# Another order of the opening on four engines, rotary tables on GpSimd, attention weights in four transfers each, and the fourth normalising moved by one place

## What was changed

Transfers: each group's projection weights and output weights come in four transfers, one per part, and each part of a later group is issued only when one more key and value projection of the group before is done. The first output weights go behind the last input rows.

```diff
-    sp.dma_start(wo_raw[:, :, :], wo[0]).then_inc(wo_in, 16)
     sp.dma_start(x_raw[:, FIRST:B, :, :], xt_b[:, FIRST:B, :, :]).then_inc(x_in[2], 16)
+    for h in range(REP):
+        sp.dma_start(wo_raw[:, h, :], wo[0, :, h, :]).then_inc(wo_in, 16)
     for g in range(1, HK):
         for n in range(len(W_PIECES)):
             sp.wait_ge(w_lo_done[n], g)
-        sp.dma_start(w_raw[:, :, :], wqkv[g]).then_inc(w_in, 16)
+        for k in range(NK):
+            sp.wait_ge(kv_projected, (g - 1) * B + k + 1)
+            sp.dma_start(w_raw[:, k, :], wqkv[g, :, k, :]).then_inc(w_in, 16)
         for n in range(len(WO_HALVES)):
             sp.wait_ge(wo_lo_done[n], g)
-        sp.dma_start(wo_raw[:, :, :], wo[g]).then_inc(wo_in, 16)
+        for h in range(REP):
+            sp.wait_ge(kv_projected, (g - 1) * B + NK + h + 1)
+            sp.dma_start(wo_raw[:, h, :], wo[g, :, h, :]).then_inc(wo_in, 16)
```

```diff
-            hold([(idx_ready, g + 1), (kc_turned, s if s >= FIRST else s - 1)])
+            hold([(idx_ready, g + 1), (kc_turned, s if s > FIRST else s - 1)])
...
+    def first_step():
+
+        gather_v(2, 2)
+        gather_k(3, 3, 0)
+        split_v(1, 1)
+        norms(3, 3)
+        table(1, 1, 0)
+        table(1, 1, 1)
+        table(0, 2, 0)
 
...
+    table(0, 1, 0)
+    table(0, 1, 1)
+    first_step()
+    for s in range(1, STEPS):
         step(s, s % B, s // B)
     pool.drain()
```

```diff
+    def first_projections():
+
+        high, low = xt_hi[:, 0], xt_lo[:, 0]
+        q_cols, kv_cols = slice(0, GQ), slice(GQ, GW)
+        kv = value_ps[:, 0:2 * D]
+        pe.wait_ge(xt_lo_done, 1)
+        for n in range(2):
+            pe.wait_ge(w_hi_done[n], 1)
+            for k in (2 * n, 2 * n + 1):
+                pe.matmul(proj_ps[:, :], high[:, k, :], w_hi[:, k, q_cols], start=k == 0, stop=False)
+                pe.matmul(proj_ps[:, :], low[:, k, :], w_hi[:, k, q_cols], start=False, stop=False)
+        for n in range(2):
+            pe.wait_ge(w_lo_done[n], 1)
+            for k in (2 * n, 2 * n + 1):
+                last = pe.matmul(proj_ps[:, :], high[:, k, :], w_lo[:, k, q_cols], start=False,
+                                 stop=k == NK - 1)
+        last.then_inc(q_chunks, Q_CALLS)
+        pe.wait_ge(w_hi_done[2], 1)
+        for k in range(NK):
+            pe.matmul(kv, high[:, k, :], w_hi[:, k, kv_cols], start=k == 0, stop=False)
+            pe.matmul(kv, low[:, k, :], w_hi[:, k, kv_cols], start=False, stop=False)
+        pe.wait_ge(w_lo_done[2], 1)
+        for k in range(NK):
+            last = pe.matmul(kv, high[:, k, :], w_lo[:, k, kv_cols], start=False, stop=k == NK - 1)
+        last.then_inc(kv_projected, 1)
+
...
-        for ks in ((0, 1), (2,), (3,)):
-            project_q(0, 0, 0, ks)
-        project_kv(0, 0, 0, range(NK))
-        for ks in ((0, 1), (2,), (3,)):
-            project_q(1, 1, 0, ks)
+        first_projections()
+        project_q(1, 1, 0, (0, 1))
+        project_q(1, 1, 0, (2,))
         turn_cached_k(0, 0)
+        project_q(1, 1, 0, (3,))
         turn_q(0, 0)
-        project_kv(1, 1, 0, range(NK))
+        project_kv(1, 1, 0, (0, 1))
         project_q(2, 2, 0, (0, 1))
+        project_kv(1, 1, 0, (2, 3))
         turn_new_k(0)
         project_q(2, 2, 0, (2,))
         project_q(2, 2, 0, (3,))
         scores(0, (0, 1))
-        project_kv(2, 2, 0, range(NK))
+        project_kv(2, 2, 0, (0,))
         scores(0, (2, 3))
         turn_cached_k(1, 1)
+        project_kv(2, 2, 0, (1,))
         turn_q(1, 1)
+        project_q(3, 3, 0, (0, 1))
+        project_q(3, 3, 0, (2,))
         turn_new_k(1)
+        project_kv(2, 2, 0, (2, 3))
+        project_q(3, 3, 0, (3,))
         scores(1, (0, 1))
         turn_probs(0, 0, 0)
-        scores(1, (2, 3))
...
+    def first_step():
+
+        turn_probs(0, 0, 1)
+        scores(1, (2,))
+        values(0, 0, 0)
+        turn_probs(0, 0, 2)
+        scores(1, (3,))
+        values(0, 0, 1)
+        turn_probs(0, 0, 3)
+        values(0, 0, 2)
+        turn_probs(0, 0, 4)
+        project_kv(3, 3, 0, (0, 1))
+        turn_cached_k(2, 2)
+        values(0, 0, 3)
+        project_kv(3, 3, 0, (2,))
+        values(0, 0, 4)
+        project_kv(3, 3, 0, (3,))
+        turn_q(2, 2)
+        turn_new_k(2)
+        project_o(0, 0, 0, (0, 1, 2))
+        scores(2, (0, 1))
+        project_o(0, 0, 0, (3,))
+        turn_probs(1, 1, 0)
+        scores(2, (2, 3))
 
     steps_ahead()
```

```diff
+    def sines_and_cosines():
+
+        act.wait_ge(setup_dve, SINES_READY)
+        act.wait_ge(setup_pool, SETUP_POOL)
+        act.activation(cosines, sines, ACT.Abs).then_inc(turned, 1)
+        act.wait_ge(turned, 1)
+        act.activation(sines, sines, ACT.Sin).then_inc(sines_done, 1)
+        act.activation(cosines, cosines, ACT.Sin, bias=half_pi[:, 0:1], scale=-1.0)\
+            .then_inc(sines_done, 1)
...
         split_x(0)
         for n in range(len(W_PIECES)):
             split_w(0, n)
+        sines_and_cosines()
         split_x(1)
-        act.wait_ge(setup_dve, SINES_READY)
-        act.activation(trig, trig, ACT.Sin).then_inc(sines_done, 1)
         copy_q(0)
+        copy_kv(0, 0)
+        hide_keys(0)
+        squares(0)
         split_x(2)
-        copy_kv(0, 0)
-        squares(0)
+        split_cached_k(0)
         copy_q(1)
-        split_cached_k(0)
+        split_x(3)
         split_q(0)
-        hide_keys(0)
+        signed_weights()
+        copy_kv(1, 1)
         split_new_k(0)
-        copy_kv(1, 1)
         squares(1)
-        split_x(3)
+        act.activation(warm[:, :], eps[:, 0:1], ACT.Exp)
+        copy_q(2)
+        split_wo(0, 0)
+        exps(0, 0, (0,))
+        split_cached_k(1)
+        exps(0, 0, (1, 2))
+        split_q(1)
+        exps(0, 0, (3,))
+        split_new_k(1)
+        split_v(0, 0)
         hide_keys(1)
-        exps(0, 0, (0,))
-        copy_q(2)
-        split_cached_k(1)
-        exps(0, 0, (1,))
-        split_q(1)
-        exps(0, 0, (2,))
-        split_new_k(1)
-        exps(0, 0, (3,))
         copy_kv(2, 2)
-        split_v(0, 0)
         squares(2)
         split_probs(0, 0, 0)
+        copy_q(3)
+        split_probs(0, 0, 1)
         exps(1, 1, (0,))
+
+    def first_step():
+
+        split_probs(0, 0, 2)
+        exps(1, 1, (1,))
+        split_x(4)
+        split_probs(0, 0, 3)
+        exps(1, 1, (2,))
+        split_probs(0, 0, 4)
+        exps(1, 1, (3,))
+        split_cached_k(2)
+        split_wo(0, 1)
+        split_o(0)
+        copy_kv(3, 3)
+        split_v(1, 1)
+        split_new_k(2)
+        split_q(2)
         hide_keys(2)
-        split_x(4)
+        squares(3)
         hide_keys(3)
+        split_probs(1, 1, 0)
+        exps(2, 2, (0,))
+        hide_keys(4)
+        split_x(5)
```

```diff
+        tables(0, (1,))
+        split_x(1)
+        tables(0, (0,))
         rotate_q(0, 0)
         add_q(0, 0)
-        tables(1, 0)
+        tables(1)
         split_x(2)
         split_cached_k(0)
+        rotate_k(0, 0)
         split_q(0)
-        rotate_k(0, 0)
+        rotate_q(1, 1)
         split_new_k(0)
-        rotate_q(1, 1)
+        split_x(3)
+        add_q(1, 1)
         maxima(0, 0, (0, 1))
-        add_q(1, 1)
+        rotate_q(2, 2)
         maxima(0, 0, (2, 3))
         split_cached_k(1)
         rotate_k(1, 1)
+        add_q(2, 2)
         split_q(1)
+        normalise(0, 0, (0,))
         split_new_k(1)
-        split_x(3)
-        normalise(0, 0, range(REP))
+        normalise(0, 0, (1, 2, 3))
         maxima(1, 1, (0, 1))
         split_probs(0, 0, 0)
-        rotate_q(2, 2)
-        maxima(1, 1, (2, 3))
-        add_q(2, 2)
-        tables(0, 1)
+
+    def first_step():
+
+        maxima(1, 1, (2,))
+        split_probs(0, 0, 1)
+        split_wo(0, 0)
+        split_probs(0, 0, 2)
+        maxima(1, 1, (3,))
+        split_x(4)
+        split_probs(0, 0, 3)
+        rotate_k(2, 2)
+        split_probs(0, 0, 4)
+        normalise(1, 1, (0, 1, 2))
+        split_cached_k(2)
+        split_o(0)
+        split_wo(0, 1)
+        split_new_k(2)
+        split_q(2)
+        normalise(1, 1, (3,))
+        maxima(2, 2, (0, 1))
+        rotate_q(3, 3)
+        split_probs(1, 1, 0)
+        add_up(0, 0)
+        maxima(2, 2, (2,))
+        add_q(3, 3)
+        maxima(2, 2, (3,))
...
-        normalise(s + 1, b1, range(REP))
+        normalise(s + 1, b1, (0, 1, 2))
         split_probs(s, b, 3)
+        normalise(s + 1, b1, (3,))
         split_probs(s, b, 4)
...
-    split_w(0, 0)
-    split_w(0, 1)
-
-    link(dve.scalar_tensor_tensor(cosines, sines, -1.0, sines, ALU.mult, ALU.min))
-    link(dve.tensor_scalar(cosines, cosines, 0.5 * PI, None, ALU.add))
     assert links[0] == SINES_READY
-    split_w(0, 2)
-    split_x(1)
-    tables(0, 0)
+    for n in range(len(W_PIECES)):
+        split_w(0, n)
     steps_ahead()
```

More of the change, by code:

```diff
@@ L73 @@
 FIRST = 3
-SINES_READY = 12
+SINES_READY = 10
 FILLED = 6
 HIDE = 2.0 ** 100
-SETUP_POOL = 3
+SETUP_POOL = 4
```

(58 more changed lines are left out.)

18 lines of the change are left out of this document (11 added, 7 removed).

## What the kernel has to compute

```python
q = einsum('bsd,ed->bse', x, Wq).reshape(bsz, seqlen, 32, 128)   # Wk, Wv: 8 heads
q = rmsnorm(q, q_norm_w); k = rmsnorm(k, k_norm_w)
pos = cache_seqlens[:, None] + arange(seqlen)[None, :]
q = rope(q, pos); k = rope(k, pos)            # t*cos and t*sin of pos*inv_freq
k_all = concatenate([k_cache[block_table], k]); v_all = concatenate([v_cache[block_table], v])
scores = einsum('bqhd,bkhd->bhqk', q, k_all) * SCALE      # masked by cache_seqlens
o = einsum('bhqk,bkhd->bqhd', softmax(scores), v_all)
return einsum('bse,de->bsd', o, Wo)
...
```

## The kernel as it stood

| | before |
|---|---|
| time, median of 3 | 1383.73 us |
| the profiled execution's own time | 1382.04 us |
| its span | 1380.2 us |
| TensorE matmul (PE) busy | 1359.4 us, 98% |
| VectorE (DVE), ScalarE (ACT), GpSimd (POOL) busy | 1229.9, 870.7, 781.9 us |
| chain that ended last | PE 83%, DVE 11%, ACT 3% |
| PE busy in 0 to 10, 10 to 20, 20 to 30 us | 8.22, 9.39, 9.10 us |
| PE busy in 30 to 40, 40 to 50, 50 to 60 us | 5.90, 8.90, 9.95 us |
| granted clock in 30 to 40 and 40 to 50 us | 0.89 and 0.94 (1.00 in every other stretch asked for) |
| PE busy in 60 to 80 us | 18.72 us of 20 |
| PE's wait for the low part of v of batch 1 (v_lo, from GpSimd) | 0.3 us, ended at 60.24 us |
| GpSimd busy in 20 to 60 us | 34.02 us of 40 |
| PE busy in 150 to 400 us | 249.03 us of 250 |

### Its profile

The page is one execution under the profiler, slowest core; times in us unless marked ns, Lnnn a source line. Parts: engine busy times, 40 slices in busy tenths (PEclk is TensorE's granted clock), DMA queues, the critical chain, the costliest instruction groups (busy, mean ns, idle before and its releaser), DMA issues.

```text
span 1380.2 us, 23374 instructions
## 1 busy us (share of the span) xinstructions
PE 1359.4 (98%) x8007; PEld 1184.0 (86%) x8007; DVE 1229.9 (89%) x2629; ACT 870.7 (63%) x2215; POOL 781.9 (57%) x816
## 2 busy tenths in 40 slices
PE   8899999999999999999999999999999999999998
PEld 6788888888888888888888888888888887888887
DVE  8999898989898989898989898999899987987782
ACT  6677676767676767676767676767777662223221
POOL 7866666666666666666666666666666610111111
PEclk9999999999999999999999999999999999999999
DMA  6111211121111111211111111111121321111212
GB/s 231 60 32 35 73 62 31 36 73 62 31 40 69 61 33 36 73 62 32 40 68 62 32 47 61 62 31 52 52 72 32 113 95 45 47 47 56 68 47 70
DMA packets 27410, 80.46 MB, mean 58 GB/s; under 512 B 9522, under 2 KB 10546, under 8 KB 23954
## 3 DMA queue, kind: packets, MB, share of 16 engines
q1 hardware_dynamic: 10898, 45.29, 9.3%
q0 software_dynamic: 16384, 33.59, 8.3%
HBM read 76.74 MB, written 2.10 MB: 57 GB/s over the span
## 4 chain that ended last, share of the span: by engine, by line
PE 83%; DVE 11%; ACT 3%; issue 1%; DVEq 0%; POOL 0%; DMA 0%; SPq 0%; ACTq 0%
PE proj_ps L110 9%; PE proj_ps L112 9%; PE proj_ps L111 9%; PE turn_ps L757 9%; PE value_ps L110 5%; PE score_ps L112 5%; PE score_ps L111 5%; PE score_ps L110 5%; PE value_ps L111 5%; PE value_ps L112 5%; PE gu_ps L110 2%; PE gu_ps L112 2%; PE gu_ps L111 2%; PE turn_ps L719 2%; ACT probs L1217 2%; PE turn_ps L726 2%
## 5 line engine op out<-in xcount | busy, mean ns | idle before, releaser
L548 POOL DMA_INDIRECT kg<-kc,idx x256 | 261.6, 1022 | 269.9 <-issue 253.8
L1217 ACT ACTIVATE probs<-probs,shift,rstd 128x640 f32<-128x640 f32 x256 | 234.4, 918 | 136.0 <-DVE shift L1612 136.0
L558 POOL DMA_INDIRECT vg<-vc,idx x256 | 252.3, 986 | 70.7 <-issue 70.7
L1648 DVE TENSOR_TENSOR pt_lo<-turn_ps,pt_hi 128x512 fp32r<-128x512 f32 x320 | 217.1, 686 | 42.7 <-ACT pt_hi L1223 41.0
L1223 ACT ACTIVATE pt_hi<-turn_ps 128x512 fp32r<-128x512 f32 x320 | 186.6, 593 | 83.8 <-PE turn_ps L757 83.5
L1623 DVE CUSTOM_DVE_ANT_0 probs<-score_ps,mask 128x640 f32<-128x640 f32 x256 | 206.7, 821 | 10.3 <-PE score_ps L112 8.8
L757 PE MATMUL turn_ps<-cst,probs 128*128 128x128 f32 x1280 | 192.1, 272 | 3.0 <-DVE probs L1641 2.1
L110 PE MATMUL proj_ps<-w_hi,xt_parts 128*128 128x256 f32 (+1 forms) x500 | 190.4, 381 | 0.6 <-issue 0.4
L757 PEld LDWEIGHTS turn_ps<-cst,probs 128*128 128x128 f32 x1280 | 157.6, 141 | 29.2 <-DVE probs L1641 3.4
L112 PE MATMUL proj_ps<-w_hi,xt_parts 128*128 128x256 f32 (+1 forms) x500 | 169.7, 339 | 0.0
L111 PE MATMUL proj_ps<-w_lo,xt_parts 128*128 128x256 f32 (+1 forms) x500 | 168.7, 337 | 0.0
(11 more groups left out here) (241 smaller groups left out, 3308.8 us busy)
## 6 DMA issues: line engine op xcount, KB each, us to landing
w_raw<-wqkv SPq DMA_DIRECT2D x7, 1536.0 KB
wo_raw<-wo SPq DMA_DIRECT2D x8, 1024.0 KB, 5.0
wa_sb<-wa SPq DMA_DIRECT2D x7, 1024.0 KB, 4.9
kg<-kc,idx POOLq DMA_INDIRECT x256, 2.6
vg<-vc,idx POOLq DMA_INDIRECT x256
wg_raw<-wg SPq DMA_DIRECT2D x2, 1376.0 KB, 6.1
wu_raw<-wu SPq DMA_DIRECT2D x1, 2752.0 KB, 10.4
wd_raw<-wd SPq DMA_DIRECT2D x1, 2560.0 KB, 12.5
```

The lines of the kernel that those rows point to most:

```text
L548: pool.indirect_dma_start(kg[:, b % 2, c, :], None, kc, bass.IndirectOffsetOnAxis(ap=idx[:, s // B % 2, b * NC + c:b * NC + c + 1], axis=0))\
L558: pool.indirect_dma_start(vg[:, b % 2, c, :], None, vc, bass.IndirectOffsetOnAxis(ap=idx[:, s // B % 2, b * NC + c:b * NC + c + 1], axis=0))\
L1217: act.activation(row, row, ACT.Exp, bias=shift[:, h:h + 1], scale=rstd[:, b % 2, h:h + 1], accum_out=sums[:, h:h + 1])\
L1648: dve.tensor_tensor(pt_lo[:, at, :], turn_ps[1 - j % 2][:, :], pt_hi[:, at, :].bitcast(F32), ALU.subtract).then_inc(p_lo_done[j], 1)
```

## Expected

TensorE was taken to bound the kernel, busy for 1359.4 of 1380.2 us. From 1383.7 us, 4.6 for the opening and 2.5 for the later steps were taken off, giving 1376.6 us, range 1371.5 to 1380.8.

## Measured

New time over old: 0.9972, so close to no change.

The kernel with the change takes 1379.94 us, the median of 9 runs (1378.03 to 1381.14), beside 1383.41 us (9 runs, 1381.82 to 1385.62) for the kernel before on the same chip. The ratio is 0.9972, 95% interval 0.9963 to 0.9981: faster by 3.5 us.

A forecast was written before the change was run, and what follows sets the result against it.

The forecast's parts named there:

- GpSimd as the floor of the opening: Opening: the low part of v of batch 1 on GpSimd, ending at 60.2 us, holds TensorE; 4.6 us counted as gained.
- Later steps: 110 to 1130 us, seven steps splitting the first weights: moving the fourth normalising behind a low part returns 2.5 us.
- The loads in four parts: Weight transfers in parts hide behind whole steps and no TensorE wait is on them: 0.
- The way to end slower that was foreseen: Opening: VectorE stands at batch 3's key rotation until GpSimd's table, some 1389 us; slower by over 0.2% had chance 0.07.

The follow-up runs named there:

- new opening alone: The changed kernel with the moved fourth normalising and the four-part loads of groups 1 to 7 taken back; 1379.78 us, ratio 0.9971.
- first trace: Profiled execution of the changed kernel in its first measurement (median 1379.94 us, ratio 0.9972); this execution took 1381.14 us.
- second trace: Profiled execution, 1379.51 us, of the changed kernel measured once more, word for word the same; median 1380.18 us, ratio 0.9979.

## Review

### Why the prediction was right or wrong

The forecast was 1376.6 us with a range of 1371.5 to 1380.8 and a chance of 0.80 for faster by over 0.2%. Measured were 1379.94 us, faster by 0.28%: right in direction and inside the range, but 3.3 us above the likeliest value. The gain forecast was 7.1 us, the gain measured 3.5.

**The main cause.** The kernel is faster because of its new opening, which lets VectorE, the engine that paced the opening before, get through its part earlier. The new opening alone gave a ratio of 0.9971 (interval 0.9959 to 0.9982; 1379.78 us against 1383.67, 3.9 us), the moved normalising alone 0.999 (0.9981 to 0.9999), the loads of the groups 1 to 7 in four parts alone 0.9998 (0.9989 to 1.0007).

**That VectorE paced it** rests on two things. The chain of work followed back from the end of the kernel before names no engine but VectorE from 32 us to 60.47 us, where it reaches the addition of the projected output that closes step 0 (started at 60.39 us). And the kernel before with unread products in TensorE's two longest waits had a granted clock of 1.00 instead of 0.59 in 38 to 42 us, yet the next wait for VectorE's low part of the probabilities grew from 0.96 to 2.38 us, and the product behind it started at 45.23 us instead of 45.27. That kernel took 1383.18 us against 1383.83, ratio 0.9997 (0.9988 to 1.0006). Its clock fell again behind the longer wait, for 3.4 us in 44 to 52 us, so it does not show that the clock is worth nothing later on. That the clock is not the gain shows in executions with a mean granted clock of 1.000: 1381.70 to 1382.45 us for the kernel before with the unread products (3 executions), 1378.03 to 1379.51 for the changed kernel (8).

**What VectorE gained** can be counted up to the start of the addition that closes step 0, at 60.39 us before and at 56.60 after, in an execution of 1379.51 us. VectorE's idle time up to there is the same, 5.91 and 5.77 us; its busy time is 3.65 us less. Some 1.9 us of that are operations: two on the cosine's argument (0.68 + 0.43 us) and four on the q table of batches 3 to 5 (0.45 + 0.34 + 0.38 + 0.35 us) are gone, 2.6 us in all, and one split of the inputs (0.7 us) now stands ahead of the addition and not behind it. The other 1.7 us are operations that took less time: the four normalisings of step 0, for one, took 3.35 us before and 0.55 + 1.54 after, where they end ahead of GpSimd's low part of v. That fewer operations fell on GpSimd's is the likely reason for the rest too; it was not tested. In five further traces of kernels with the new opening that addition came 3.42 to 4.19 us earlier than before, and that of step 1 3.10 to 3.90 us. How the gain divides over the single moves was not tested; this count is an argument, not an experiment.

**The step that failed: GpSimd as the floor of the opening.** The prediction took the low part of v of batch 1, which ended at 60.2 us on GpSimd, as what holds TensorE, and counted 4.6 us from what leaves GpSimd ahead of it. GpSimd did get that far ahead: the low part ends at 55.02 us. But in the first trace after the change TensorE started the products that need it at 59.92 us, after 1.37 us of waiting for VectorE's low part of the probabilities; in the second trace at 56.82 us, after 1.35 us of the same. In the kernel before with unread products in TensorE's waits the low part was ready 1.1 us earlier than before, at 59.06 us, TensorE did not wait for it, and the product still started later, at 60.75 us instead of 60.24. The wait for GpSimd in the trace of before was 0.3 us long, which should have warned: a releaser that comes last by 0.3 us is a floor for 0.3 us, and the next one, here VectorE, stands right below it. The term of 4.6 us came out, read at the end of step 1, as 1.2 us in the first trace and 3.5 us in the second; that the second comes near the forecast is in part luck, as the time came from VectorE and not from GpSimd's floor.

**Why the first trace shows so little of it.** Both traces run the same program. In the first one ScalarE's first rounding of the weights starts at 8.23 us, in the second at 7.07, because the weights arrive later, while GpSimd's later operations start at nearly the same times in both (the low part of v at 33.85 and 34.51 us, the q table at 40.06 and 40.15). VectorE, 0.6 us late by then, falls on GpSimd's operations: three normalisings from 33.12 us take 3.12 us instead of 1.54, the low part of the output weights (wo_lo) at 39.80 us 3.34 instead of 1.21. TensorE then waits 1.88 us, and in 44 to 48 us its granted clock is 0.57. Behind that VectorE is held three times more, in a normalising at 52.90 us (1.81 us) and in two half rotations from 56.79 us (1.24 and 1.22 us, 0.41 elsewhere).

The first two holds do not cost the 3 us by themselves. With unread products put into TensorE's wait both were there, 3.12 and 3.34 us, and TensorE got on at 43.59 us, nearly as late as in the first trace (43.80). But its clock stayed at 1.00, VectorE reached the normalising 1.0 us earlier and was not held there, and the addition that closes step 0 came at 56.97 us instead of 59.69. So the loss is the fall of the clock together with the later holds that the delay leads into; with one trace of each, what else differed between the two executions is not excluded. Two more runs agree that no single hold is the cause. With the q table's work on GpSimd reduced to tiny operations the three normalisings still took 3.12 us, and the addition came 3.48 us earlier than before. And with wo_lo moved ahead to 36.42 us, where it took 1.22 us, the kernel still had a median of 1380.4 us (ratio 0.9978).

**Later steps.** Forecast were 2.5 us from moving the fourth normalising behind a low part. The idle time it aimed at did go, from 2.7 to 0.6 us. Run alone, the edit gave 1.15 us in the trace and 1.8 us by the medians (the interval allows 0.1 to 2.6). The mechanism was right and the term was sized about double, for two reasons. The forecast put 4.4 us of waits into seven steps; only 2.7 us stand there (0.74, 0.73 and five times 0.24). The other 1.7 us stand ahead of value products near 480, 1100 and 1124 us, and they stayed (1.6). And a removed wait did not give back its length: 0.24 us of idle time gave 0.08 to 0.10 us a step, 0.46 us gave 0.32.

**The loads in four parts** were put at 0 and came out at 0, for the groups 1 to 7.

**A loss that the prediction had not in its sum.** In all six traces of kernels with the new opening TensorE waits about 1.8 us for the low part of y near 1340 us, in all four traces without it 0.4 us, although the code there is the same: 1.35 us given back. What is seen of it follows below; its cause is open.

The terms fit together: about 3.5 us from the opening (the second trace) plus 1.15 from the later steps less 1.35 from the late wait are 3.3 us, and 3.5 were measured.

**The way to end slower that was foreseen**, VectorE standing at the key rotation of batch 3 until GpSimd's table is ready, for 1389 us, did not come: GpSimd ends the key tables of batches 3 to 5 at 58.9 us, and between 52 and 76 us the only idle time of VectorE in the trace is 0.4 us for ScalarE.

### What to carry to other kernels

Where several engines are near full in a stretch, the engine that ends a wait is only the last by its margin: look at how long that wait is, and at which engine has hardly any idle time in the stretch, before you call a producer the floor. To learn whether an engine's gaps or its lower clock cost time, fill the gaps with unread work, and read more than the time: if the next wait grows by what the filling gave back, another engine paces up to there; and look further on, whether the clock now falls in a later place. When you ask what made an engine earlier, add up its busy and its idle time over the whole stretch: idle time used in one window can stand again in the next. A removed idle row is worth its length only where nothing else ends close behind it; here it was worth a third to two thirds.

### What the runs showed of the hardware that was not expected

**VectorE and GpSimd hold each other for whole instructions, either way round.** In the changed kernel the low part of the output weights, a subtraction on 128x1024 (wo_lo), took 3.34 us when it started at 39.80 us, just ahead of the first of GpSimd's two q-table operations at 40.06 us. The second of them ended at 42.05 us, and wo_lo 1.1 us later, about its own length. It took 1.21 us when it started at 39.73, ahead of GpSimd's small power at 40.00 us, and then that power took 2.01 us instead of 1.17. An indirect gather of GpSimd at 42.21 us took 1.80 us instead of the usual 0.95 and ended 0.9 us after the held wo_lo. Subtractions that read PSUM and SBUF (pt_lo) were not stretched beside a table: two took 1.28 us together in the kernel before at 44.54 us, with GpSimd's key table running from 43.75 to 45.47 us. The Trainium skill, page "SBUF — State Buffer", section "SBUF: two separate sides", says that VectorE and GpSimd share a port pair that is an exclusive lock: VectorE's operations take it in a two-port mode, or with two SBUF inputs (these only against a GpSimd operation that reads SBUF), and whoever starts first holds it for the whole instruction. The stretched lengths and the untouched pt_lo agree with it. The case at 39.80 us does not, as the trace dates the starts: VectorE started 0.26 us first and was the one held, and it was so again with the start at 39.60 us and the table at 39.87. The gather of GpSimd before it, which ran until 40.04 us, is no sufficient reason: with the small power in the table's place a gather ran until 39.97 us, 0.24 us past the start of wo_lo, and wo_lo was not held. Why the order is turned round there stays open.

**A late stall of small operations on VectorE.** Timeline of VectorE of the kernel before:
```profile
1332.48 0.16 DVE L1975 SCALAR_TENSOR_TENSOR edge<-count,slope 128x1 f32<-128x1 f32 x1
```
and of the changed one:
```profile
1330.47 1.13 DVE L2121 SCALAR_TENSOR_TENSOR edge<-count,slope 128x1 f32<-128x1 f32 x1
```
The same operation on 128x1 takes 1.13 us instead of 0.16 (1.16 in the second trace). Waits of TensorE in 1318 to 1345 us, the kernel before:
```profile
PE out_ps L1032 <- DVE yt_lo L1902: 0.4, 1, 0.4
```
and the changed one:
```profile
PE out_ps L1041 <- DVE yt_lo L2048: 1.8, 1, 1.8
```
The wait is 1.36 us longer and the small operation 0.97, so that this stall reaches TensorE is likely and not shown. Both kernels have a stall of the same kind earlier (0.90 us for a 128x1 operation at 1235.71 us before, 0.89 at 1233.32 after), where no wait of TensorE hangs on it; so the stall near 1330 us did not move there from another place, it is one more. The new opening alone has it too (1.15 us). Why an edit a thousand microseconds ahead brings it stays open.

**Executions of one kernel split by TensorE's clock.** Of 20 executions of the changed kernel 8 had a mean granted clock of 1.000 and took 1378.03 to 1379.51 us, 12 had 0.997 to 0.999 and took 1379.76 to 1382.54; the runs of the kernel before beside the experiments had 0.995 to 0.998. Two slower executions were traced, and the clock falls in a different place in each. In the first trace of the changed kernel (1381.14 us) it is 0.57 in 44 to 48 us. In that of the new opening alone (1381.17 us, the others 1379.09 to 1379.89) the steps are 3.83 us ahead of before to the last, and the clock is 0.83 in 1350 to 1360 us, where every other trace has 1.00. So the split does not come from the opening alone. What makes the clock fall in one execution and not in the next was not found.
